# Retention and FFN kernel: 17 down products in place of 18, root chains over eight tiles, and a new order of work on GpSimd

## What was changed

The low part of h's last 64 columns is put where the high part's 64 repeated rows were, and the repeated rows of wdown_hi hold the weights of those columns in place of zeros; so the last chunk of the third pass falls away, and a tile has 17 down products. VectorE's split of h becomes one operation of 640 columns and one of 64 partitions by 128 columns. The root chains of the last layer norm take eight tiles at a time for tiles 0 to 23 (the last eight stay in two chains of four), and ScalarE's norms follow them, two tiles a body. GpSimd rescales x of tile n+2 ahead of h times inverse, and computes h's block scales, which VectorE did (the last tile's stays on VectorE).

```diff
--- before.py
+++ after.py
@@ -45,6 +45,7 @@
 FC = -(-FF // P)
 F_AT = [min(P * c, FF - P) for c in range(FC)]
 F_OLD = FC * P - FF
+FULL = (FC - 1) * P
 EPS = 1e-5
 FP4_MAX, SCALE_MIN = 6.0, 1e-12
 TIE_DOWN = 1.0 + 2.0 ** -22
@@ -75,6 +76,7 @@
 NORM_STEPS = 8
 QUAD = 4
 QUAD_STEPS = 12
+EIGHT = 2 * QUAD
 
 
 def slot(h):
@@ -184,13 +186,13 @@
         (hT_hi, wdown_hi), (hT_lo, wdown_lo) = (
             views(w[:].rearrange("p c n -> p (c n)"), (2, FC * P), (FC, DM)) for w in (win_hi, win_lo))
         h_fp4 = quantiser("h", FF, 2, unit=h_unit, rounder=h_size)
-        h_shifted = sem("h_shifted")
+        h_shifted, h_scaled = sem("h_shifted"), sem("h_scaled")
         xq = sb("xq", [P, 2, DM])
         xq_hi = sb("xq_hi", [P, 2, KC, P], F32R)
         xq_lo = sb("xq_lo", [P, 2, KC, P], F32R)
-        stats2 = sb("stats2", [P, QUAD, 6])
-        moments2 = sb("moments2", [P, QUAD, 2])
-        quad = {k: sb(k + "2", [P, QUAD]) for k in ("var", "root", "rsq", "fine", "poly", "rstd", "shift")}
+        stats2 = sb("stats2", [P, EIGHT, 6])
+        moments2 = sb("moments2", [P, EIGHT, 2])
+        quad = {k: sb(k + "2", [P, EIGHT]) for k in ("var", "root", "rsq", "fine", "poly", "rstd", "shift")}
 
 
         ld_const, ld_proj, ld_w4, ld_decay = (sem(s) for s in ("ld_const", "ld_proj", "ld_w4", "ld_decay"))
@@ -324,6 +326,15 @@
         def width(n):
 
             return DM * len(tiles_of(n))
+
+        def chain_of(n):
+
+            first = n - n % QUAD - EIGHT - QUAD
+            if n - n % QUAD == QUAD:
+                return 0, range(QUAD - LAG, QUAD), None
+            if first >= 0 and first % EIGHT == 0 and n < TILES:
+                return 1 + first // EIGHT, range(EIGHT), first
+            return None
 
         def loads(n, b):
 
@@ -543,7 +554,8 @@
                 old = DM if c + 2 == FC else BANK
                 act.activation(wdown_hi[:, c:c + 2].rearrange("p c n -> p (c n)")[:, 0:old], src[:, 0:old], ACT.Copy).then_inc(w_hi_ready, 1)
                 if old < BANK:
-                    act.activation(wdown_hi[F_OLD:P, c + 1], src[F_OLD:P, old:BANK], ACT.Copy).then_inc(w_hi_ready, 1)
+                    for rows in (slice(0, F_OLD), slice(F_OLD, P)):
+                        act.activation(wdown_hi[rows, c + 1], src[F_OLD:P, old:BANK], ACT.Copy).then_inc(w_hi_ready, 1)
 
             def split_xq(n, b):
                 act.wait_ge(xT_done, n + 1)
@@ -562,8 +574,9 @@
                 need(act, z_done, n - 1)
                 act.activation(hT_hi[:, b], turned_h, ACT.Copy).then_inc(hT_hi_ready, 1)
 
-            def norm_out(n, slot, ready):
-                act.wait_ge(quad_ready, QUAD + ready)
+            def norm_out(n, chain):
+                slot = n % EIGHT
+                act.wait_ge(quad_ready, QUAD * (chain + 1))
                 act.activation(x1[:, n], x1[:, n], ACT.Identity, bias=quad["shift"][:, slot:slot + 1], scale=quad["rstd"][:, slot:slot + 1]).then_inc(out_ready, 1)
 
             def norm_last_x1(n):
@@ -598,21 +611,22 @@
                         norm_last_x1(t)
                 elif n in (9, 15, 21):
                     round_x_from({9: TILES, 15: TILES + 2, 21: TILES + 4}[n])
-                if k == 3 and valid(n - 11) and valid(n):
-                    for slot in (0, 1):
-                        norm_out(n - 11 + slot, slot, n - 7)
-                if k == 0 and valid(n - 12) and valid(n):
-                    for slot in (2, 3):
-                        norm_out(n - 12 + slot, slot, n - 8)
-                if n == TILES + 1:
-                    for slot in (2, 3):
-                        norm_out(TILES - 3 * QUAD + slot, slot, TILES - 2 * QUAD)
+                group, part = divmod(n - EIGHT - QUAD - 3, EIGHT)
+                if 0 <= group < 3 and part < QUAD and n < TILES:
+                    for t in range(2):
+                        norm_out(EIGHT * group + 2 * part + t, 1 + group)
+                if n == TILES:
+                    for t in range(TILES - 14, TILES - 12):
+                        norm_out(t, 3)
+                elif n == TILES + 1:
+                    for t in range(TILES - 12, TILES - EIGHT):
+                        norm_out(t, 3)
                 elif n == TILES + 2:
-                    for slot in range(QUAD):
-                        norm_out(TILES - 2 * QUAD + slot, slot, TILES - QUAD)
+                    for t in range(TILES - EIGHT, TILES - QUAD):
+                        norm_out(t, 4)
                 elif n == TILES + QUAD:
-                    for slot in (0, 1):
-                        norm_out(TILES - QUAD + slot, slot, TILES)
+                    for t in range(TILES - QUAD, TILES - 2):
+                        norm_out(t, 5)
 
             def finish(n):
                 if 1 <= n < W_GROUPS - len(GU_GROUPS):
@@ -836,12 +850,14 @@
                                   ALU.bitwise_and).then_inc(w_fp4["step"], 2)
 
             def h_max(n):
+                need(dve, h_scaled, n)
                 dve.tensor_reduce(h_fp4["amax"][:], over_blocks(h[:, n % 2]), AX.X, ALU.max, apply_absolute_value=True).then_inc(h_fp4["step"], 1)
 
             def h_scale(n, b):
-                need(dve, h_fp4["ready"], n - 1)
                 dve.wait_ge(h_fp4["step"], H_STEPS * n + 1)
-                dve.tensor_scalar(h_fp4["scale"][:, b], h_fp4["amax"][:], 1.0 / FP4_MAX, SCALE_MIN, ALU.mult, ALU.max)
+                if n == TILES - 1:
+                    dve.wait_ge(h_fp4["ready"], n - 1)
+                    dve.tensor_scalar(h_fp4["scale"][:, b], h_fp4["amax"][:], 1.0 / FP4_MAX, SCALE_MIN, ALU.mult, ALU.max)
                 dve.tensor_scalar(h_fp4["inv"][:], h_fp4["amax"][:], -TIE_DOWN / FP4_MAX, -SCALE_MIN * TIE_DOWN,
                                   ALU.mult, ALU.min).then_inc(h_fp4["step"], 1)
 
@@ -948,7 +964,7 @@
 
             def turn_weights(group):
 
-                dve.wait_ge(w_hi_ready, group + 1 + (group == W_GROUPS - 1))
+                dve.wait_ge(w_hi_ready, group + 1 + 2 * (group == W_GROUPS - 1))
                 if group < len(GU_GROUPS):
                     c, r, m = GU_GROUPS[group]
                     cols = slice(P * r, P * (r + m))
@@ -962,14 +978,15 @@
                 last = dve.tensor_tensor(flat(wdown_lo), src[:, 0:old], flat(wdown_hi).bitcast(F32), ALU.subtract)
                 if old < BANK:
                     dve.tensor_tensor(wdown_lo[F_OLD:P, c + 1], src[F_OLD:P, old:BANK], wdown_hi[F_OLD:P, c + 1].bitcast(F32), ALU.subtract)
-                    for part in (wdown_hi, wdown_lo):
-                        last = dve.memset(part[0:F_OLD, c + 1].bitcast(F32), 0.0)
+                    last = dve.memset(wdown_lo[0:F_OLD, c + 1].bitcast(F32), 0.0)
                 last.then_inc(w_lo_ready, 1)
 
             def split_h(n, b):
                 dve.wait_ge(hT_hi_ready, n + 1)
                 need(dve, z_done, n - 1)
-                dve.tensor_tensor(hT_lo[:, b], turned_h, hT_hi[:, b].bitcast(F32), ALU.subtract).then_inc(hT_lo_ready, 1)
+                dve.tensor_tensor(hT_lo[:, b, 0:FULL], turned_h[:, 0:FULL], hT_hi[:, b, 0:FULL].bitcast(F32), ALU.subtract)
+                dve.tensor_tensor(hT_hi[0:F_OLD, b, FULL:FC * P], turned_h[F_OLD:P, FULL:FC * P],
+                                  hT_hi[F_OLD:P, b, FULL:FC * P].bitcast(F32), ALU.subtract).then_inc(hT_lo_ready, 1)
 
             def add_out(n, b):
                 dve.wait_ge(z_done, n + 1)
@@ -1037,7 +1054,7 @@
             def quad_root(done, slots, first):
                 at = among(slots)
                 dve.wait_ge(quad_step, done + 11)
-                if first > 0:
+                if first:
                     dve.wait_ge(out_ready, first)
                 elif first == 0:
                     dve.wait_ge(x1_ready, TILES)
@@ -1082,10 +1099,13 @@
             def ffn_body(n, k):
                 b = k % 2
                 out, quant = valid(n - 5), valid(n - 1)
-                first = n - 2 * QUAD - k
-                chain = first >= -QUAD and n < TILES
-                slots = range(QUAD) if first >= 0 else range(QUAD - LAG, QUAD)
-                done = QUAD_STEPS // QUAD * (first + QUAD)
+                chain = chain_of(n) is not None
+                if n >= TILES:
+                    number, slots, first = 4, range(QUAD), TILES - EIGHT
+                elif chain:
+                    number, slots, first = chain_of(n)
+                if chain or n >= TILES:
+                    done = QUAD_STEPS * number
                 if n > TILES:
                     return last_bodies(n, b, slots)
                 if out:
@@ -1094,12 +1114,12 @@
                     dve.wait_ge(h_done, n)
                     h_max(n - 1)
                 if out:
-                    out_stats(n - 5, (n - 5) % QUAD)
+                    out_stats(n - 5, (n - 5) % EIGHT)
                 if quant:
                     h_scale(n - 1, 1 - b)
                 if chain:
                     if k == 0:
```

(35 more changed lines are left out.)

## The program it belongs to

```python
def fp4_quant_dequant(x):                      # blocks of 16 along the last axis
    scale = jnp.maximum(jnp.max(jnp.abs(xb), axis=-1, keepdims=True) / 6.0, 1e-12)
    idx = jnp.searchsorted(_MID, jnp.abs(xb / scale))
    return (_GRID[idx] * jnp.sign(xb / scale) * scale).reshape(shape)
def _L0_ffn_ref(x, w_gate, w_up, w_down):      # x [2, 2048, 256], inner width 704
    h = jax.nn.silu(fp4_linear(x, w_gate)) * fp4_linear(x, w_up)
    return fp4_linear(h, w_down)
x = _layernorm(x + _L0_attn_ref(x, ...), axis=-1)   # retention of 8 heads, gated, projected
x = _layernorm(x + _L0_ffn_ref(x, ...), axis=-1)
```

## The kernel as it stood

| | |
|---|---|
| time, median of 3 runs | 580.38 us (580.29 to 581.14) |
| the profiled execution: its own time / its span | 580.19 us / 578.4 us |
| busy share of the span, TensorE (PE) / VectorE (DVE) | 97% / 89% |
| busy share of the span, ScalarE (ACT) / GpSimd (POOL) | 58% / 40% |
| stretch 400 to 440 us: busy PE / DVE / ACT / POOL | 40.00 / 38.86 / 18.82 / 22.67 us |
| stretch 400 to 540 us: DVE waits for PE, at line 1075 | 5.3 us in total, 7 times |
| granted TensorE clock, mean | 0.994 of full speed |

### Profiler output for the unedited kernel

How to read it: one execution, slowest core, us unless ns; L and a number is a source line. 1 busy time by engine, 2 the same in 40 slices (tenths; PEclk the granted TensorE clock), 3 DMA queues, 4 the chain that set the end, 5 groups by cost and what they waited for, 6 DMA issues and landing times.

```text
span 578.4 us, 14053 instructions
## 1 busy us (share of the span) xinstructions
PE 560.5 (97%) x4432; PEld 485.5 (84%) x4432; DVE 514.3 (89%) x1283; ACT 337.2 (58%) x818; POOL 228.6 (40%) x260
## 2 busy tenths in 40 slices
PE   7999999999999999999999999999999999999984
PEld 4788888888888888888888788889999999999984
DVE  7667878999999999999999899999999999888896
ACT  4455766776686676768667744434445545445342
POOL 3211121435334353533434224555654655644420
PEclk9999999999999999999999999999999999999988
DMA  6700110110111011011101000000010100000002
GB/s 209 227 34 29 56 47 12 56 54 22 33 54 45 9 54 54 7 47 54 38 17 36 20 19 1 1 0 2 1 38 1 38 20 19 19 19 19 19 19 92
DMA packets 24983, 22.32 MB, mean 39 GB/s; under 512 B 2025, under 2 KB 21874, under 8 KB 24946
## 3 DMA queue, kind: packets, MB, share of 16 engines
q1 hardware_dynamic: 24130, 20.27, 11.5%
q10 hardware_dynamic: 816, 1.57, 0.8%
HBM read 17.63 MB, written 4.20 MB: 38 GB/s over the span
## 4 chain that ended last, share of the span: by engine, by line
PE 84%; DVE 7%; issue 4%; POOL 3%; ACT 1%; DMA 1%; ACTq 0%; DVEq 0%; POOLq 0%
PE wide_banks L1364 57%; PE wide_banks L1435 9%; PE wide_banks L1412 4%; PE wide_banks L1552 3%; PE wide_banks L1423 3%; PE turn L1461 3%; PE turn L1398 2%; PE wide_banks L1448 2%; DVE shared L854 1%; POOL shared L1325 1%; PE turn L1561 1%; DVE shared L859 1%; DVE shared L676 1%; POOL shared L1330 1%; DMA x<-in_w_in 1%
## 5 line engine op out<-in xcount | busy, mean ns | idle before, releaser
L1330 POOL TENSOR_TENSOR shared<-shared,h_scale 128x704 f32<-128x704 bf16 x31 | 43.0, 1389 | 78.4 <-DVE shared L859 76.1
L1364 PE MATMUL wide_banks<-win_hi,x_hi 128*128 128x512 f32 x192 | 65.4, 422 | 3.6 <-DVE win_lo L937 1.8
L1435 PEld LDWEIGHTS wide_banks<-shared 128*128 128x128 f32 x512 | 62.0, 192 | 2.8
L461 ACT ACTIVATE shared<-opened,rstd 128x64 f32<-128x64 f32 x240 | 63.5, 339 | 1.0
L558 ACT ACTIVATE shared<-wide_banks 128x512 f32<-128x512 f32 x64 | 29.6, 462 | 53.7 <-PE wide_banks L1364 53.2
L1435 PE MATMUL wide_banks<-shared 128*128 128x64 f32 x512 | 60.6, 271 | 0.0
L1364 PE MATMUL wide_banks<-win_hi,x_lo 128*128 128x512 f32 x192 | 60.4, 396 | 0.0
L1364 PE MATMUL wide_banks<-win_lo,x_hi 128*128 128x512 f32 x192 | 60.3, 395 | 0.0
L1364 PE MATMUL wide_banks<-wgu_hi,xq_hi 128*128 128x512 f32 (+1 forms) x192 | 59.7, 392 | 0.6 <-DVE xq_lo L1067 0.6
L427 ACT ACTIVATE shared<-shared 128x704 bf16<-128x704 f32 x32 | 25.3, 791 | 54.6 <-POOL shared L1325 52.2
L1364 PE MATMUL wide_banks<-wgu_lo,xq_hi 128*128 128x512 f32 (+1 forms) x192 | 56.5, 375 | 0.0
(11 more groups left out here) (146 smaller groups left out, 1443.8 us busy)
## 6 DMA issues: line engine op xcount, KB each, us to landing
xf<-in_x_feat SPq DMA_DIRECT2D x32, 128.0 KB, 2.3
tab<-in_tables SPq DMA_DIRECT2D x16, 256.0 KB, 2.7
xt<-in_x_tok SPq DMA_DIRECT2D x32, 128.0 KB, 2.1
out<-x SPq DMA_DIRECT2D x32, 128.0 KB, 1.7
x<-in_w_in ACTq DMA_DIRECT2D x3, 512.0 KB, 5.4
w<-in_w_gu SPq DMA_DIRECT2D x1, 1408.0 KB, 8.8
w<-in_w_down SPq DMA_DIRECT2D x1, 704.0 KB, 10.2
wgu_lo<-pow_dram SPq DMA_DIRECT2D x1, 576.0 KB, 4.4
```

The source lines that it names most:

```text
L461: last = act.activation(gated[:, b, cols], opened[:, b, cols], ACT.Copy, scale=rstd[:, b, 1 + k:2 + k])
L1330: pool.tensor_tensor(over_blocks(hq[:, b]), over_blocks(h_steps[:, b]), spread(h_fp4["scale"][:, b]), ALU.mult).then_inc(h_fp4["ready"], 1)
L1364: last = pe.matmul(dst, lhs, rhs, start=k == 0, stop=k == len(parts) - 1)
L1435: last = pe.matmul(mixed[:, r, DV * at:DV * (at + 1)], ret[:, slot(k)], vs[:, b, DV * k:DV * (k + 1)], start=False, stop=k >= HEADS - 2, s ...
```

## Forecast, written ahead of the run

TensorE was taken to bound 24 FFN bodies from about 386 to 550 us; 2.9 us there, 0.5 before 386 us and 0.2 in the tail sum to 3.6 us, so 576.8 us, range 575.2 to 578.4.

## Measured

Change in run time: -0.14%.

| | before | after |
|---|---|---|
| time, median of 20 runs | 580.42 us | 579.23 us |
| lowest and highest | 580.26 and 581.14 us | 579.02 and 582.28 us |
| profiled execution: its own time / its span | 580.19 / 578.4 us | 580.34 / 578.4 us |
| last transposition of an x tile on TensorE begins at | 543.48 us | 541.71 us |
| busy in 387 to 463 us, PE / DVE | 76.00 / 73.98 us | 75.61 / 73.90 us |

By the medians 1.2 us were gained, where 3.6 us were forecast; the range ended at 578.4 us. The ratio of the means is 0.9986, interval 0.998 to 0.9992, or 0.8 us. The two gains differ, because the runs after spread: 14 of 20 lie between 579.0 and 579.9 us and six at 580.2 or above; the profiled one is among the six, so its tail is read beside that of another kernel further down.

The account below looks back on a forecast made before the run.

Parts of the forecast that it names:

- One down product is 0.12 us, so a body becomes 6.74 us: TensorE, FFN bodies: six down products take 0.72 us, so one fewer per tile shortens the body from 6.86 to 6.74 us.
- 24 bodies give 2.9 us: About 386 to 550 us: TensorE bounds 24 FFN bodies without a gap, so the shorter body gives 2.9 us.
- VectorE has 0.26 us a body to spare: VectorE waits for TensorE 5.3 us in 20 bodies, about 0.26 us each, so it can keep up.
- VectorE's load falls by 0.1 us or more a body: Block scale saves 0.11 us, eight-tile chains 0.12, split's second operation costs about 0.1; load falls as much as TensorE's.
- The part before 386 us gives 0.5 us: Chain through VectorE and GpSimd before 386 us: earlier x and less VectorE work give 0.5 us (0 to 1.5).
- The tail gives 0.2 us: At the end, two down products and a little VectorE time change, giving about 0.2 us.
- The sum: Whole kernel: 2.9 + 0.5 + 0.2 = 3.6 us gained, so 576.8 us.
- GpSimd has room, so its new order and the scales fit: GpSimd has some 3 us idle in a body, so the block scale and new order fit.
- The strongest way to the other side: VectorE, or its rounding loop through GpSimd, becomes the bound: 0.15 us more in 24 bodies, 581 us; slower 0.04.

## Review

### Why the prediction was wrong

The direction was right and the size was not: 1.2 us were gained (580.42 to 579.23) where 3.6 had been forecast. The main cause is VectorE. The scheme with 17 products takes 0.12 us a body from TensorE, but it splits the low part of h into two VectorE operations, and these cost VectorE 0.28 us more a body. From 387 to 463 us VectorE had been within 0.05 us a body of TensorE (6.81 and 6.86 us), so it became the bound and TensorE could not use its shorter body: after the change VectorE's bodies took 6.84 us there, and TensorE's 6.84 on average too (385.54 to 467.58 us). With the small operation left out of the changed kernel (and with it the low part of h's last 64 columns), the time fell from 579.23 to 576.32 us. With that operation alone put on top of the kernel before, whose TensorE work stayed as it was, the time rose from 580.83 to 585.15 us.

Step by step, as the prediction put it (a body is the work on one tile, 36 down, gate and up products before the change and 35 after):

- **One down product is 0.12 us, so a body becomes 6.74 us.** Right. Where TensorE is the bound, the bodies are 6.74 us apart: 466 to 542 us in the changed kernel, and 385 to 540 us in the kernel without the small operation.
- **24 bodies give 2.9 us.** Wrong, since TensorE was not the bound in all of them. It waited for the low part of x, a VectorE result, at 425 us (0.59 us) and 466 us (0.28 us): the x transpositions at 419.27 and 426.66 us are 7.39 apart in place of 6.74, and those at 453.65, 460.50 and 467.58 us 6.85 and 7.08. These three intervals lose 0.65 + 0.11 + 0.34 = 1.1 us. Of 2.9 us some 1.8 were left, 1.7 of them in the 23 bodies from 386 us to the last x transposition.
- **VectorE has 0.26 us a body to spare.** This is the step that failed. The 5.3 us of waiting for TensorE between 400 and 540 us were spread over 20 bodies, but they came in seven waits, and the average covers two stretches with different limits. Taken by stretch, VectorE waited 0 us from 387 to 463 and 6.9 us from 463 to 550. In the first it also carries the quantisation of the last x tiles, and in two bodies of six its rounding step of h is held up by GpSimd (1.7 us for 0.88).
- **VectorE's load falls by 0.1 us or more a body.** Wrong in sign. The second operation was put at 0.1 us more and costs 0.28: 1.14 us from start to start for the pair, for 0.86. Moving the block scale was put at 0.11 us and the eight-tile root chains at 0.12 more; with both, and the new order, VectorE's 13 bodies up to 463 us took 6.86 us (373.58 to 462.79) where with the 17 down products alone they had taken 6.98, so together they saved 0.12 and not 0.23. Part of that is the scale: from the start of x's statistics to that of the reciprocal it took 0.66 us before (402.21 to 402.87) and 0.59 after (402.82 to 403.41), 0.07 less; the chains were not measured by themselves. The sum is 0.28 less 0.12, so 0.16 us more a body and not 0.1 less. Between 387 and 463 us, nearly at the limit, that sign decided: the eleven bodies there took VectorE 6.84 us each for 6.81, though 1.4 us of waits that it had before, for ScalarE and for issue, 0.13 a body, were gone.
- **The part before 386 us gives 0.5 us.** It gave 0.1 (the transposition at 385.64 us came at 385.54). The same cause: without the small operation it gave 0.76 (384.88 us).
- **The tail gives 0.2 us.** It lost about 0.6. From the last x transposition to the end of the down products it took 26.86 us before and 27.43 in the changed kernel with TensorE kept at full clock: the transpositions of h of the last two tiles wait for the split of the tile ahead, and so for the small operation twice. The second comes 4.55 us after the first before the change, 4.97 in the changed kernel (the rows below) and 4.42 with the small operation left out, where the whole part took 26.30 us. In the tail of before the clock had fallen too, at 560.6 to 564 us, but it cost little there, since TensorE could not have begun the second transposition much earlier: it began at 565.18 us, 0.14 behind the end of VectorE's split. TensorE's timeline before and after:

```profile
560.63 1.49 PE L1552 MATMUL wide_banks<-ident,shared 128*128 128x128 f32 x6 [2.09 <-DVE win_lo L972]
...
565.18 0.85 PE L1552 MATMUL wide_banks<-ident,shared 128*128 128x128 f32 x6
```

```profile
558.95 0.84 PE L1580 MATMUL wide_banks<-ident,shared 128*128 128x128 f32 x6 [2.53 <-DVE win_hi L988]
...
563.92 0.84 PE L1580 MATMUL wide_banks<-ident,shared 128*128 128x128 f32 x6 [2.10 <-DVE win_hi L988]
```

- **The sum.** 543.48 less 541.71 is 1.8 us gained up to the last x transposition, less 0.6 in the tail, gives 1.2, which is what was measured by the medians. The tail is that of the kernel kept at full clock, whose median is within 0.1 us of the changed kernel's.
- **GpSimd has room, so its new order and the scales fit.** Right, but I took the order as neutral, and it is not. With the old order in the changed kernel the last x transposition came 1.46 us later (543.17 for 541.71). The median time rose by 2.4 us, to 581.61; the rest of it is not the order, since the tails of the two profiled executions took 28.62 and 28.63 us to the end of the down products, but more executions of the longer kind, whose cause was not traced. In the old order x's rescale stands behind h times inverse, and so behind VectorE's inverse; TensorE then waited 3.3 us for x in ten bodies between 387 and 475 us, and in the new order not at all. The order takes one of two ways out through which a late VectorE holds up TensorE.
- **The strongest way to the other side** named the right engine, VectorE, and gave it 0.04 for slower. The reason given, eight aggregations in one body, was a part only: they took 0.63 us in the body at 424 us, where TensorE's longest wait lies; with the aggregations kept and the small operation left out there was no wait. The loop from VectorE's rounding through GpSimd and ScalarE, the other half of that path, did set four of the eleven bodies between 387 and 463 us, at 7.1 us each; but such bodies had taken VectorE 7.2 to 7.3 us before the change, and took 7.1 without the small operation, so it is not where the gain went.

The parts need each other. The 17 down products alone made the kernel slower (582.13 us for 580.44), the rest alone gained 0.8 us (580.06 for 580.83), and together they gained 1.2.

Why the small operation costs 0.42 us when it runs for 0.29: VectorE operations that need nothing of one another otherwise start 0.08 to 0.1 us before the one ahead has ended (402.16 to 402.88 us for a duration of 0.81), but here neither it nor the one behind it does (404.04, 404.86 and 405.18 us, with durations of 0.81 and 0.29). The 0.13 us by which 0.42 exceeds 0.29 are 0.10 in front of it, the overlap lost there, and a gap of 0.03 behind it. It reads partitions 64 to 127 and writes 0 to 63, where its neighbours start at partition 0. The Trainium skill, VectorE: DVE Perf Modes, section "Two Vector instructions with no wait between them", states that an instruction whose input or output starts in another group of 32 partitions than the last one in that memory is held until all earlier Vector instructions have finished. This trace agrees, with 0.82 us in place of 0.72 in front of the operation and 0.32 for 0.29 behind it. No run here moved the operation to partition 0, so the hold as the cause is argued and the price is measured.

### What to carry to other kernels

Slack of the second-busiest engine has to be read in the stretch in which it is tightest: list who waits for whom in each stage, and where that engine does not wait for the leading one, take its load per body, start to start, as the bound. A saving on the leading engine that is paid with even a small operation on the next one needs both balances, and the price of an operation is the distance between the starts of its neighbours with and without it. When an engine runs close to the bound, put work that does not depend on it ahead of work that does in every other stream, as GpSimd's new order did.

### What the runs showed of the hardware

- A VectorE operation of 64 partitions by 128 columns, with its inputs in other partitions than its neighbours' and its output in others than its inputs, cost 0.42 us of start-to-start time at a duration of 0.29 us, behind a split of 640 columns (1.14 for 0.72) and behind one of 768 (1.27 or 1.28 for 0.86). Removing 128 of 768 columns of a PSUM subtraction saved 0.14 us (0.86 to 0.72).
- VectorE's rounding step with two SBUF inputs does not run beside a GpSimd operation that began first: it takes 0.88 us alone, and 1.69 us here. Timeline of the changed kernel:

```profile
412.27 1.27 POOL L1291 TENSOR_TENSOR x_unit<-x_unit,x_rounder 128x512 f32<-128x512 f32 x1
412.60 1.69 DVE L870 SCALAR_TENSOR_TENSOR shared<-shared 128x704 f32<-128x704 bf16 x1
```

  It ended at 414.29 us, 0.75 us behind GpSimd's end at 413.54, about its own length. The Trainium skill, SBUF — State Buffer, section "SBUF: two separate sides", says that the two engines share one port pair as an exclusive lock, which a VectorE operation with two SBUF inputs needs, and that the one that starts first keeps it for its whole instruction. The trace agrees; such bodies took VectorE 7.1 us (407.31 to 414.39 us) where quiet ones took 6.7. With GpSimd's old order VectorE's step began first (413.12 us), and the same GpSimd operation, begun at 413.37, took 1.79 us for 1.27.
- TensorE's granted clock fell to 0.50, 1.2 GHz, at 566 to 568 us, after TensorE had stood idle for 2.5 us and 2.1 us between 556.4 and 563.9; with 17 extra products in those gaps it stayed at 1.00, and the slowest of nine runs took 579.33 us, where six of 20 had taken 580.2 to 582.3. Where the fall comes sets its price: in the kernel before with the 17 down products alone it came at 562 to 564 us, ahead of a wait of TensorE for VectorE, and cost nothing (27.40 us from the last x transposition to the end of the down products, for 27.43 in the changed kernel at full clock), and on the last down products it cost 1.2 us (28.63).
